# A two-layer attention and mixture-of-experts kernel: other filling products, wider relative products, a moved branch, and a split normalisation

### What does this kernel compute?

```python
x = x + attention0(ln_c(x))     # 12 heads of 16; scores get rel_h[q,k_row] + rel_w[q,k_col]
t = to_tokens(x)
t = t + moe0(ln_t(t))           # 8 experts, hidden 432..1584, silu(g)*u, top 2 of softmax;
                                # moe0 returns its own input plus the weighted sum
x = from_tokens(t)
x = x + attention1(ln_c(x))     # same shape, no relative terms
t = to_tokens(x)
t = t + moe1(ln_t(t))           # 8 experts, hidden 768, relu, biases, top 2 renormalised
```

### What was edited?

- `relative`: the moving operand of each of the 64 products repeats its line three times, not twice (144 columns in place of 96). The surplus is overwritten by the next product, as before.
- Filling products: other counts in place, and new ones after the transposes of the second norm, around the last output products, and ahead of the first `turn` of both layers. In layer 1 the ones before the scores wait for an earlier semaphore, and the first scores no longer wait for all of k.
- Layer 0's branch stands behind all eight experts on TensorE. The second layer is built twice, once in each arm, the usual one first. On the other engines the branch stays where it was.
- Layer 1: the last `combine` of TensorE stands ahead of the second branch; on VectorE the last expert goes into both arms of it.
- The norm ahead of attention: VectorE scales tile 0, ScalarE tile 1; the transposes of tile 0 wait for tile 0 alone. The exponent -0.5 comes from a memset in place of the constants' DMA.
- Transposes of the selection matrices are issued at later steps (`PAIR_AT`).

```diff
+LINES = 3
-KEEP_START, KEEP_TURN, KEEP_SCORES, KEEP_ROUTE, KEEP_PLACE, KEEP_NORM = 12, 3, (8, 2), 12, 2, 10
+KEEP_START, KEEP_TURN, KEEP_SCORES, KEEP_FIRST, KEEP_ROUTE, KEEP_PLACE, KEEP_NORM = 18, 7, (8, 6), (4, 6), 7, 4, 15
+KEEP_TAIL = 2
...
-        PAIR_AT = ((0, 0), (0, 1), (1, 0), (2, 0))
+        PAIR_AT = (((0, 0), (0, 3), (1, 2), (2, 0)), ((0, 0), (0, 2), (1, 1), (2, 0)))
...
 # GpSimd
-                nc.gpsimd.tensor_tensor(rstd[:], var_eps[:], small[:, 0:1].to_broadcast([P, TT]), ALU.pow).then_inc(rstd_ready, 1)
+                nc.gpsimd.tensor_tensor(rstd[:], var_eps[:], minus_half[:].to_broadcast([P, TT]), ALU.pow).then_inc(rstd_ready, 1)
...
 # ScalarE
-            def scale_x(layer):
-                act.wait_ge(shift_ready, layer + 1)
-                for t in range(TT):
+            def scale_x(n):
+                act.wait_ge(shift_ready, n + 1)
+                for t in range(1 - n % 2, TT):
...
             for layer in range(2):
+                scale_x(2 * layer)
                 norm_T(2 * layer)
...
 # VectorE, norm(n) with n even
-                    for t in range(TT):
-                        ... both tiles scaled here
+                    nc.vector.scalar_tensor_tensor(shift[:, 1:2], mean_var[:, 1, 0:1], -1.0, rstd[:, 1:2], ALU.mult, ALU.mult).then_inc(shift_ready, 1)
+                    ... tile 0 scaled here .then_inc(xn_turned, 1)
...
-                    stream(layer, main[layer], main_steps[layer], "main")
+                    stream(1, main[1], main_steps[1][:first_step[1][E - 1]], None)
...
-                    jobs(dve, job, lambda k: dve.wait_ge(main[1]["combined"], E + k))
+                    jobs(dve, job, lambda k: dve.wait_ge(main[1]["combined"], E + k),
+                         lambda: stream(1, main[1], main_steps[1][first_step[1][E - 1]:], "main"))
...
 # TensorE
                 last.then_inc(xnT_psum, 1)
+                if n % 2 == 1:
+                    keep_clock(KEEP_TAIL)
...
-                        out_ap = bank[banks[i // 8]][:, at:at + 2 * HG * GRID].rearrange("p (a g c) -> p a g c", a=2, g=HG)
-                        line = lines[:, i].unsqueeze(1).to_broadcast([P, 2, HG, GRID])
+                        out_ap = bank[banks[i // 8]][:, at:at + LINES * HG * GRID].rearrange("p (a g c) -> p a g c", a=LINES, g=HG)
+                        line = lines[:, i].unsqueeze(1).to_broadcast([P, LINES, HG, GRID])
...
-                pe.wait_ge(k_ready, HG * (layer + 1))
                 pe.wait_ge(ones_set, 4)
-                keep_clock(KEEP_SCORES[layer], 5)
+                if layer == 0:
+                    pe.wait_ge(k_ready, HG)
+                    keep_clock(KEEP_SCORES[0], 5)
+                else:
+                    pe.wait_ge(q_split, HG + 1)
+                    keep_clock(KEEP_SCORES[1], 2)
+                    pe.wait_ge(k_ready, HG + 2)
                 scores(layer, 0)
...
                 scores(layer, 1)
+                pe.wait_ge(k_ready, HG * (layer + 1))
+                pe.wait_ge(q_split, HG * (layer + 1))
+                keep_clock(KEEP_FIRST[layer], 5)
                 pe.wait_ge(v_ready, TT * (layer + 1))
...
                 last.then_inc(oT_psum, 1)
+                keep_clock(KEEP_TAIL)
...
                 last.then_inc(proj_psum, 1)
+                keep_clock(KEEP_TAIL)
...
-                    extra_passes(pe, tail, extra, skipped)
-                else:
-                    for n in main_steps[1]:
-                        one(n)
-                    finish()
-                    jobs(pe, job, lambda k: combine_last(E + k - 1))
+                for n in main_steps[layer]:
+                    one(n)
+                finish()
+                combine(layer, sems, E - 1, weightedT[:, E - 1], False, True)
...
             experts(0)
+            most = largest_count(pe)
+
+            def second_layer():
+                keep_clock(KEEP_NORM)
+                norm_T(2)
+                ... attend, norm_T, router, places_of, experts as before
+                jobs(pe, job, lambda k: combine_last(E + k - 1) if k > 0 else None)
+
+            with pe.If(most < SLOTS + 1):
+                second_layer()
+            with pe.Else():
+                extra_passes(pe, most, extra, skipped)
+                second_layer()
```

More of the change, by code:

```diff
@@ L92, in metaformer_kernel @@
         ones = sb("ones", [P])
+        minus_half = sb("minus_half", [1])
         bias_qm = sb("bias_qm", [2, HG])
@@ L207, in metaformer_kernel @@
         bias_landed = sem("bias_landed")
-        ones_set, zeros_set = sem("ones_set"), sem("zeros_set")
+        ones_set, zeros_set, half_set = sem("ones_set"), sem("zeros_set"), sem("half_set")
         vec_step = sem("vec_step")
-        stats_ready, rstd_ready, xn_ready = sem("stats_ready"), sem("rstd_ready"), sem("xn_ready")
+        stats_ready, rstd_ready, xn_turned, xn_scaled = sem("stats_ready"), sem("rstd_ready"), sem("xn_turned"), sem("xn_scaled")
         xnT_psum, xnT_act, xnT_vec = sem("xnT_psum"), sem("xnT_act"), sem("xnT_vec")
@@ L298, in metaformer_kernel, with scaled_count @@
         PICK_JOB_AT, GATHER_JOB_AT, COPY_JOB_AT = (4, 1), (5, 2), (6, 0)
-        def xn_count(n):
-            return TT * (n + 1)
+        def scaled_count(n):
+            return 3 * (n // 2) + 1 + 2 * (n % 2)
         def largest_count(eng):
@@ L307, in largest_count, with extra_passes @@
             return eng.value_load(counts[0:1, E:E + 1], min_val=0, max_val=TOK)
-        def extra_passes(eng, tail, body, skipped):
+        def extra_passes(eng, most, body, skipped):
             def one_pass(i):
@@ L319, in one_pass, with jobs @@
                                 eng.drain().then_inc(s, k)
[L321 to L328, removed]
+            one_pass(1)
+            with eng.If(most > 2 * SLOTS):
+                one_pass(2)
+            with eng.Else():
                 eng.drain().then_inc(passed, 1)
-            with eng.Else():
-                tail()
-        def jobs(eng, body, otherwise):
+            eng.drain().then_inc(passed, 1)
+        def jobs(eng, body, otherwise, tail=lambda: None):
             eng.wait_ge(jobs_ready, 1)
@@ L342, in rest @@
                 with eng.If(number > k):
+                    if k == 0:
+                        tail()
                     body(k)
@@ L422, in _ @@
             nc.gpsimd.memset(ones[:], 1.0).then_inc(ones_set, 1)
-            pool.wait_ge(ones_set, 3)
-            pool.wait_ge(const_landed, 16)
+            nc.gpsimd.memset(minus_half[:], -0.5).then_inc(half_set, 1)
+            pool.wait_ge(half_set, 1)
             for n in range(4):
@@ L438, in _ @@
                     nc.gpsimd.tensor_copy(ones_b[:], ones[:]).then_inc(ones_set, 1)
+                    pool.wait_ge(const_landed, 16)
                     nc.gpsimd.tensor_copy(upper_b[:], upper).then_inc(ones_set, 1)
@@ L493, in scale_x @@
                                          x[:, t, P:C].unsqueeze(1).to_broadcast([P, 2, CL]), ACT.Identity,
-                                         bias=shift[:, t:t + 1], scale=rstd[:, t:t + 1]).then_inc(xn_ready, 1)
+                                         bias=shift[:, t:t + 1], scale=rstd[:, t:t + 1]).then_inc(xn_scaled, 1)
             def load_table(func):
@@ L525, in stream @@
                         ins.then_inc(sems["hidden_act"], 1)
-                    if main_layer is not None and (e, t) in PAIR_AT[1::2]:
-                        copy_weightedT(layer, PAIR_AT.index((e, t)))
+                    if main_layer is not None and (e, t) in PAIR_AT[layer][1::2]:
+                        copy_weightedT(layer, PAIR_AT[layer].index((e, t)))
             nc.scalar.dma_start(att_hi[:, 0:W_V], weights_hi[0][:, 0:W_V]).then_inc(att_landed[0], 16)
@@ L581, in _ @@
                 norm_T(2 * layer + 1)
-                scale_x(layer)
+                scale_x(2 * layer + 1)
                 for t in range(TT):
@@ L599, in _ @@
                     stream(0, main[0], main_steps[0][:TAIL], 0)
-                    extra_passes(act, lambda: stream(0, main[0], main_steps[0][TAIL:], 0),
-                                 lambda i, e: stream(0, over[i], steps_of(0, e)),
-                                 lambda i, e: [(over[i]["silu_ready"], len(steps_of(0, e)))])
+                    most = largest_count(act)
+                    with act.If(most > SLOTS):
+                        stream(0, main[0], main_steps[0][TAIL:], 0)
+                        extra_passes(act, most, lambda i, e: stream(0, over[i], steps_of(0, e)),
+                                     lambda i, e: [(over[i]["silu_ready"], len(steps_of(0, e)))])
+                    with act.Else():
+                        stream(0, main[0], main_steps[0][TAIL:], 0)
                     load_table(ACT.Exp)
@@ L641, in norm @@
                     dve.wait_ge(rstd_ready, n + 1)
-                    for t in range(TT):
[L643 to L647, removed]
```

(74 more changed lines are left out.)

### What did one profiled run look like?

How to read it: one execution, slowest core, us unless ns; L and a number is a source line. 1 busy time by engine, 2 the same in 40 slices (tenths; PEclk the granted TensorE clock), 3 DMA queues, 4 the chain that set the end, 5 groups by cost and what they waited for, 6 DMA issues and landing times.

```text
span 257.2 us, 4193 instructions
## 1 busy us (share of the span) xinstructions
PE 229.9 (89%) x1572; PEld 203.5 (79%) x1572; DVE 102.7 (40%) x335; ACT 70.3 (27%) x200; POOL 41.7 (16%) x67
## 2 busy tenths in 40 slices
PE   7689989969989999999969969499969999999992
PEld 7469967639878999999759758386638799999981
DVE  1341467752823222212212241775554837433220
ACT  2041047725121221211211401554523122111100
POOL 2320210006691000000000010300014890000000
PEclk9798589995999999999999998755697999999996
DMA  7999999304000000000000069990000000500001
GB/s 237 406 437 422 456 421 436 154 3 146 0 3 0 0 3 0 3 0 1 3 8 3 0 212 425 423 407 8 0 0 1 3 0 4 183 0 3 0 3 34
DMA packets 4844, 31.15 MB, mean 121 GB/s; under 512 B 648, under 2 KB 2128, under 8 KB 2640
## 3 DMA queue, kind: packets, MB, share of 16 engines
q1 hardware_dynamic: 4240, 30.01, 28.6%
q10 hardware_dynamic: 576, 0.79, 1.0%
HBM read 30.59 MB, written 0.20 MB: 120 GB/s over the span
## 4 chain that ended last, share of the span: by engine, by line
PE 79%; issue 6%; DVE 5%; POOL 4%; ACT 3%; DMA 2%; SPq 0%; DVEq 0%; ACTq 0%; POOLq 0%
PE bank L1181 15%; PE bank L1168 12%; PE bank L1166 7%; PE bank L1050 6%; PE bank L1170 6%; PE bank L947 6%; PE bank L1189 5%; PE bank L1035 4%; PE bank L1011 4%; PE bank L975 3%; POOL scratch L476 3%; PE bank L1062 3%; DMA const<-const_dram 2%; PE bank L1198 1%; PE bank L1128 1%
## 5 line engine op out<-in xcount | busy, mean ns | idle before, releaser
L1181 PE MATMUL bank<-w,scratch 128*96 128x192 f32 (+2 forms) x228 | 52.1, 330 | 0.1
L1168 PE MATMUL bank<-scratch,w 128*128 128x192 f32 (+3 forms) x168 | 43.5, 340 | 0.2 <-issue 0.2
L778 DVE TENSOR_TENSOR scratch<-scratch,bank 128x96 f32<-128x96 f32 (+5 forms) x60 | 15.2, 253 | 57.5 <-ACT scratch L518 53.6
L1166 PE MATMUL bank<-scratch,w 128*128 128x96 f32 (+3 forms) x168 | 30.8, 265 | 2.6 <-issue 2.5
L1166 PEld LDWEIGHTS bank<-scratch,w 128*128 128x128 f32 (+3 forms) x168 | 27.8, 186 | 5.9 <-issue 5.8
L1181 PEld LDWEIGHTS bank<-w,scratch 128*96 128x96 f32 (+2 forms) x228 | 30.7, 164 | 1.5 <-issue 0.4
L518 ACT ACTIVATE scratch<-bank 128x96 f32<-128x96 f32 (+5 forms) x60 | 15.0, 249 | 58.9 <-PE bank L1170 58.9
L1170 PE MATMUL bank<-scratch,w 128*128 128x96 f32 (+3 forms) x168 | 29.9, 260 | 0.0
L1170 PEld LDWEIGHTS bank<-scratch,w 128*128 128x128 f32 (+3 forms) x168 | 29.0, 186 | 0.8 <-issue 0.3
L947 PE MATMUL bank<-ones 128*128 128x128 f32 x126 | 24.3, 373 | 3.3 <-ACT scratch L546 1.8
L947 PEld LDWEIGHTS bank<-ones 128*128 128x128 f32 x126 | 23.0, 281 | 3.9 <-ACT scratch L546 2.1
(11 more groups left out here) (170 smaller groups left out, 270.9 us busy)
## 6 DMA issues: line engine op xcount, KB each, us to landing
w<-experts_dram SPq DMA_DIRECT2D x9, 1152.0 KB, 13.3
w<-experts_dram SPq DMA_DIRECT2D x1, 3624.0 KB, 41.4
w<-experts_dram SPq DMA_DIRECT2D x1, 3024.0 KB, 33.3
w<-experts_dram SPq DMA_DIRECT2D x1, 2496.0 KB, 26.6
w<-experts_dram SPq DMA_DIRECT2D x1, 2016.0 KB, 21.2
w<-experts_dram SPq DMA_DIRECT2D x1, 1704.0 KB, 15.9
w<-experts_dram SPq DMA_DIRECT2D x1, 1416.0 KB, 12.3
w<-experts_dram SPq DMA_DIRECT2D x1, 1272.0 KB, 9.4
```

The lines of the kernel that those rows point to most:

```text
L778: nc.vector.tensor_tensor(hidden[0:m, n % RING, 0], silu_g[0:m, n % 2, :], up_bank(n)[0:m, 1], ALU.mult).then_inc(sems["hidden_vec"], 1)
L1166: nc.tensor.matmul(tile[:, 0], w0[:, begin + long[0]:begin + long[0] + m], hi, start=True, stop=False, skip_group_check=True)
L1168: nc.tensor.matmul(tile.rearrange("p u s -> p (u s)"), w0[:, begin + short:begin + short + m], lo.rearrange("p u s -> p (u s)"), start=Fal ...
L1181: ins = nc.tensor.matmul(y_bank(e)[0:SLOTS, 0:C], hidden[0:m, n % RING, u], w0[0:m, begin + at:begin + at + C], start=t == 0 and u == 0, s ...
```

### What were the times without the change?

| what | value |
|---|---|
| time, median of 3 runs | 259.39 us (258.77 to 260.37) |
| the profiled execution, its own time | 259.34 us |
| its span, first to last instruction | 257.2 us |
| mean granted TensorE clock | 0.898 of full |
| TensorE matmul busy | 229.9 us, 89% of the span |
| VectorE, ScalarE, GpSimd busy | 102.7, 70.3, 41.7 us |
| chain of work that ended last | TensorE 79%, issue 6%, VectorE 5%, GpSimd 4%, ScalarE 3%, DMA 2% |
| filling products (L947) | 126 records, 24.3 us |

### What was expected?

TensorE was taken to bound the kernel, with gains where it waits, fills too long or runs at half clock. Four pieces (8.0 us) plus half the clock's gain made 12 us of about 17, hence 247.5 us, range 241 to 254.5.

### What happened to the run time?

Faster: a run takes 7.9% less time than it did.

The kernel after takes 238.61 us (median of ten runs, 238.07 to 239.25) against 259.88 us before in the same comparison; the ratio is 0.9207, 95% interval 0.9187 to 0.9227. Four of the ten runs before, at 265.07 to 267.62 us, were slow ones and are not in the ratio. The profiled execution took 239.29 us, its span is 237.2 us (257.2 before), and the mean granted clock rose from 0.898 to 0.990. Where the kernel before showed a half, the clock row of the page now shows nines up to its last digit. TensorE is still the busiest engine, 218.8 us or 92% of the span.

A forecast was written before the change was run, and what follows sets the result against it.

The forecast's parts named there:

- half the clock's gain: Whole kernel: the four nearly safe pieces, 8.0 us, plus half of the clock's gain were expected, 12 us together.
- if every clock holds: Whole kernel: TensorE at full clock in every stretch the change acts on; about 17 us would go.
- the three stretches that the sum priced by the clock: Layer 1's attention 4 us, both layers' projections 4 us, relative products with the fill behind them perhaps 2 us.
- a feared loss: Behind layer 0's moved branch: 15 filling calls can end after the transposes could start, losing 1 to 2 us.
- The second attention at full clock: Layer 1, 168 to 186 us: VectorE bounds next, three six-microsecond stretches shrink to about 4.6 us each, giving 4 us.
- The projections: Layer 1's 4.33 us at half clock falls to about 2.2 us; with layer 0's like it, 4 us.
- The relative products: 9.97 us of products, half as wide again, might hold full clock: perhaps 2 us with the fill behind them.
- The routers: Fills of 5.19 and 4.41 us: 7 calls replace 12, saving 2.1 and 1.8 us if VectorE's routing is done.
- The branch of layer 0: The 2.46 us of load and branch before layer 0's last expert move to TensorE's wait for layer 1's norm.
- the forecast's premise that the experts run without gaps: Experts of both layers: TensorE runs at full clock without gaps there, and they stay as they are.
- The end: Kernel's end: 1.65 us go, since the last combine now stands ahead of the branch.
- a clock that falls nevertheless: Relative products cost 3 to 5 us more, half-clock fills delay 6 us; near 262 us; slower had chance 0.04.

### Why was the prediction wrong: half the clock's gain was written off, and more than all of it came?

The main cause: TensorE no longer falls to half clock between its first products and the last combine. With the filling products and the wider relative products alone put into the kernel before, it took 242.7 us at a mean clock of 0.990, and its traced span was 17.6 us shorter than before; with those parts alone taken out of the changed kernel it took 257.97 us at 0.899. The change as a whole went from 259.88 to 238.61 us, below the forecast range of 241 to 254.5 us.

- **The step that failed: the sum took only half of the clock's gain.** The forecast had about 17 us "if every clock holds", took 12 of them, and so came to 247.5 us. Every stretch held. The forecast had no row that spoke for half: the trace showed each fall behind a wait of TensorE or a run of narrow products, and the change puts work into each of these places. This step alone does not close the gap. With the full 17 us the sum is 242.4 us, still 3.8 us too long: the three stretches that the sum priced by the clock gave 13.5 us where it had 10, a feared loss did not come, and the later transposes of the selection matrices, which have no term in the sum, gave 1.4 us. Against these stands the end, which cost 2.1 us where a gain was booked.
- **The second attention at full clock: forecast 4 us, measured 5.4** (its turns took 18.73 us before, 13.35 after). That VectorE would be the next bound did not come true: in the 13.35 us TensorE is busy for 11.94 and VectorE for 10.53, so both are near the bound and TensorE is still the nearer. With the fills ahead of its first scores cut from six calls to two, and those ahead of its first turn left out, TensorE idled 2.29 us, the clock fell, and the attention with its projection took 2.8 us more.
- **The projections: forecast 4 us for two layers, measured 4.2 from each projection to the next stage** (9.46 to 7.78 us and 12.54 to 10.05 us), but the near match is partly luck. The forecast read layer 1's 4.33 us as all at half clock and expected 2.2. The clock was at half for the first 3.0 us only, so the products fell to 2.83 us; both layers' products gave 3.2 us, and the other 1.0 us lies between layer 1's projection and its first turn. With the shorter fills back ahead of both projections, layer 0's products fell to half clock again (4.51 us), layer 1's did not (2.83 us, as also without any of the clock parts). So in layer 1 the moved branch and the split norm are enough; which of the two does it was not tried.
- **The relative products: forecast perhaps 2 us with the fill behind them, measured 4.0** (9.97 to 7.81 us, and 6.90 to 5.09 us from their end to the first turn). With the line repeated twice again, not three times, the clock fell in mid-stage although TensorE had no gap, and this stretch took 2.35 us more. The third copy buys the clock, and it costs nothing that shows; TensorE's weight loads are busy for 10.00 of 10.00 us there before and 7.95 of 8.00 after, which suggests that the loads and not the columns set the pace.
- **The routers: forecast 3.9 us, measured 4.5** (2.74 and 1.76 us), but not by fewer fills alone, so the near match is luck. With the new fills ahead of the routers left out and the seven calls behind them kept, the stages took 1.4 and 1.5 us more: there the clock fell again, as before. Without the new fills, the stages were only 1.55 us shorter than before (1.30 and 0.25).
- **The branch of layer 0: forecast 2.46 us, measured 2.0** of the 3.35 us that the experts of layer 0 lost. TensorE passes its moved branch in 0.09 us: the last combine ends at 136.44 us and the fill begins at 136.53. ScalarE and VectorE still branch ahead of the last expert, and TensorE waits 0.98 us for them:

```profile
121.04 0.39 ACT L521 ACTIVATE scratch<-bank 128x96 f32<-128x96 f32 x2 [3.33 <-issue]
121.76 0.42 DVE L786 TENSOR_TENSOR scratch<-scratch,bank 128x96 f32<-128x96 f32 x2 [3.77 <-ACT scratch L521]
...
122.16 0.54 PE L1211 MATMUL bank<-w,scratch 128*96 128x192 f32 x2 [0.98 <-DVE scratch L786]
```

- **The later transposes of the selection matrices: no term in the forecast, measured 1.4 us**, the rest of the 3.35. In the kernel before, TensorE waited 0.91 us for GpSimd at the start of the experts of layer 0, and it did so again when only the clock parts were put into that kernel; in the changed kernel this wait is gone. So the forecast's premise that the experts run without gaps was wrong there. In the kernel before:

```profile
72.82 0.42 PE L1198 MATMUL bank<-const,scratch 128*96 128x128 f32 x2 [0.91 <-POOL scratch L476]
```

- **The end: forecast 1.65 us less, measured 2.1 us more** (54.53 to 56.62 us). This wait was put down to the wrong branch. On this input one expert of layer 1 has more than 96 tokens, so a further job of products runs, and the "issue" stands behind that job, at the jump to the last combine of all. The jump is still there: from the job's last product to the end of that combine 3.7 us pass in both kernels. About 1.1 us of the loss is the combine that was moved ahead of the job, where it must now wait 0.45 us for VectorE's copy with no other products to fill the time. The other 1.0 us lies behind all products, in the store of the output: it landed 3.0 us after its issue, against 2.0 before. Why was not tried; over the kernels here it took from 2.0 to 3.0 us.

```profile
229.26 0.35 DVE L775 COPY scratch<-bank 96x192 f32<-96x192 f32 x1 [0.98 <-PE bank L1211]
231.73 1.18 PE L1219 MATMUL bank<-scratch,w 96*128 96x192 f32 x4 [2.51 <-issue]
```

- **The feared loss of 1 to 2 us behind the moved branch did not come.** The 15 filling calls behind that branch began at 136.53 us and lasted 3.61 us, and the first transpose began at 139.97 us, as they ended; from the last combine to the projection it became 0.39 us shorter.

The rival, a clock that falls nevertheless, held nowhere in the changed kernel ahead of the last combine.

### What carries over to other kernels?

Where a row shows half clock, look at what TensorE did just before, a wait or a run of narrow products, and price the work that the change puts there at the full clock, not at half of its gain. Read an "issue" wait by the instruction behind it, and find out which arm of which branch that is, before booking it as saved. When an edit moves instructions, compare stage by stage: shorter fills ahead of the projections cost 1.3 us in their stages, no fills ahead of the routers 3 us, and neither showed a loss in the time, because the wait at a later jump vanished and the output's store landed sooner.

### What did the runs show of the hardware?

- The same kind of branch cost TensorE from 0.09 to 2.5 us. With the usual arm next in line it took 0.09 us; with the usual arm behind the rare one, in the kernel before, TensorE idled 2.53 us ahead of the last expert of layer 0; the jump to the last combine at the end cost up to 2.35 us. The Trainium skill, "Runtime: NRT & Kernel Launch", section "Instruction fetch mechanics", says that the prefetch is sequential and that a taken branch to a target outside the pages at hand must fetch it first. The traces agree: as the wait of 2.11 us at the end of the changed kernel begins, one packet of 16 KB moves on the instruction queue q8 (at 229.33 us, for 0.93 us). In all six kernels whose last combine waited, TensorE went on 1.4 to 1.6 us after the end of such a packet.
- That jump's wait differed between kernels whose code from the job on is the same. It was 2.11 us in the changed kernel and 2.35 us with two line copies, where the number of instructions is the same and the packet took 1.17 us. In kernels with fewer instructions ahead of it, it was absent with the shorter fills ahead of the projections and with no fills ahead of the routers, though a packet moved there too; and with fewer fills in the second attention it fell in the middle of the last combine, between one product and the next:

```profile
232.31 0.76 PE bank L1219 x3
233.06 1.58 issue
234.64 0.44 PE bank L1219
```

That the place in the instruction memory decides this was not tried by itself.
- In the relative products, the clock fell to 1.2 GHz (0.50) while TensorE was busy without a gap, under products of 96 columns with a weight load each, and stayed at 2.4 GHz (1.00) when they had 144 columns.
- Without the clock parts the turns of layer 0 ran at 0.53 for most of their length and took 18.12 us; in the kernel before, with the same counts of fills ahead of the scores, they took 13.86 us at 1.00. What decides between the two stayed open. Each figure is from one traced execution, and the executions of the kernel before that ran beside the experiments had mean clocks from 0.863 to 0.924.
